# Splitting the later half of attention's probability product into high and low halves

**Trace summary.** The page is one execution under the profiler, slowest core; times in us unless marked ns, Lnnn a source line. Parts: engine busy times, 40 slices in busy tenths (PEclk is TensorE's granted clock), DMA queues, the critical chain, the costliest instruction groups (busy, mean ns, idle before and its releaser), DMA issues.

```text
span 740.3 us, 13863 instructions
## 1 busy us (share of the span) xinstructions
PE 713.6 (96%) x3111; PEld 481.7 (65%) x3111; DVE 603.2 (81%) x2705; ACT 392.2 (53%) x781; POOL 115.8 (16%) x92
## 2 busy tenths in 40 slices
PE   5699999999999998999999999999999999999997
PEld 4456666666666665687777776766666666666664
DVE  5899899999899965666666678979988999998963
ACT  3455455545555544675666666654544554554542
POOL 3212112112112100000000012112112112112100
PEclk9999999999999999999999999999999999999999
DMA  9767665566765550000000000555677766677770
GB/s 253 167 138 165 134 138 118 118 148 143 146 135 115 122 109 1 0 1 1 1 0 0 0 2 1 119 114 118 144 160 162 159 150 131 144 159 163 156 166 29
DMA packets 53522, 78.34 MB, mean 106 GB/s; under 512 B 5216, under 2 KB 19184, under 8 KB 53488
## 3 DMA queue, kind: packets, MB, share of 16 engines
q1 hardware_dynamic: 51280, 77.36, 48.2%
q10 hardware_dynamic: 2208, 0.59, 0.4%
HBM read 72.70 MB, written 5.24 MB: 105 GB/s over the span
## 4 chain that ended last, share of the span: by engine, by line
PE 80%; DVE 11%; ACT 4%; issue 4%; POOL 1%; DMA 0%; DVEq 0%; ACTq 0%; POOLq 0%
PE psum L1202 32%; PE psum L1145 10%; PE psum L1144 10%; PE psum L1146 10%; PE psum L1346 6%; PE psum L1182 3%; DVE nmax L1024 3%; PE psum L1210 2%; PE psum L1175 2%; PE psum L1335 2%; ACT shared L583 2%; PE psum L1359 2%; DVE zn L1038 1%; ACT wb L423 1%; DVE x_sb L1050 1%
## 5 line engine op out<-in xcount | busy, mean ns | idle before, releaser
L478 ACT ACTIVATE shared<-s_sb 128x512 f32<-128x512 f32 x288 | 181.7, 631 | 245.8 <-DVE s_sb L895 201.5
L1202 PE MATMUL psum<-shared,w_f 128*128 128x512 f32 x576 | 293.2, 593 | 0.0
L1144 PE MATMUL psum<-x_hi,w_hi 128*128 128x512 f32 x288 | 223.9, 777 | 0.5 <-DVE s_sb L895 0.4
L895 DVE SCALAR_TENSOR_TENSOR s_sb<-psum,wb 128x512 f32<-128x512 f32 x256 | 176.2, 689 | 41.1 <-PE psum L1146 35.5
L1202 PEld LDWEIGHTS psum<-shared,w_f 128*128 128x128 f32 x576 | 102.0, 189 | 23.3 <-issue 3.3
L1145 PE MATMUL psum<-x_lo,w_hi 128*128 128x512 f32 x288 | 114.7, 398 | 0.0
L1146 PE MATMUL psum<-x_hi,w_lo 128*128 128x512 f32 x288 | 114.1, 396 | 0.0
L1144 PEld LDWEIGHTS psum<-x_hi,w_hi 128*128 128x128 f32 x288 | 55.0, 191 | 69.3 <-issue 61.7
L1145 PEld LDWEIGHTS psum<-x_lo,w_hi 128*128 128x128 f32 x288 | 55.1, 191 | 64.8 <-issue 64.4
L379 POOL TENSOR_TENSOR roots<-powers,neg_half 128x8 f32<-128x8 f32 x28 | 45.9, 1638 | 204.6 <-DVE powers L875 204.6
L366 POOL TENSOR_TENSOR x_lo<-x_f,x_hi 128x512 fp32r<-128x512 f32 x32 | 41.9, 1310 | 168.7 <-ACT x_hi L423 168.7
(11 more groups left out here) (133 smaller groups left out, 1081.3 us busy)
## 6 DMA issues: line engine op xcount, KB each, us to landing
wb<-scratch SPq DMA_DIRECT2D x128, 512.0 KB, 8.5
out<-x_sb SPq DMA_DIRECT2D x16, 256.0 KB, 9.8
x_sb<-in_L_attn_x SPq DMA_DIRECT2D x4, 256.0 KB, 5.7
scratch<-wT SPq DMA_DIRECT2D x32, 32.0 KB, 1.9
w_raw<-in_L_ffn_W ACTq DMA_DIRECT2D x1, 512.0 KB, 5.2
w_raw<-in_L_ffn_W SPq DMA_DIRECT2D x1, 512.0 KB, 6.6
w_raw<-in_L_ffn_Ws ACTq DMA_DIRECT2D x1, 64.0 KB, 7.6
w_raw<-in_L_ffn_Ws SPq DMA_DIRECT2D x1, 64.0 KB, 6.4
```

The lines of the kernel that those rows point to most:

```text
L478: nc.scalar.activation(g_f[:, j % RING, :], s_sb[:, j % RING, :], ACT.Square).then_inc(F.sq_done, 1)
L895: ins = nc.vector.scalar_tensor_tensor(s_, h_, 0.0, wb[:, u, c, :], ALU.max, ALU.mult)
L1144: mm(out_, l_hi, r_hi, start=start, stop=False)
L1202: mm(o_ps[u], w2_f[:, c, :], g_f[:, j % RING, :], start=(c == 0), stop=(c == NCH - 1)).then_inc(F.down_done, 1)
```

**Timings so far.**

| | us |
|---|---|
| median of 3 runs | 742.59 (742.31 to 742.6) |
| the profiled execution, its own time | 742.01 |
| its span | 740.3 |
| busy: TensorE matmul (PE) | 713.6 (96%) |
| busy: TensorE weight load (PEld) | 481.7 (65%) |
| busy: VectorE (DVE) | 603.2 (81%) |
| busy: ScalarE (ACT) | 392.2 (53%) |
| busy: GpSimd (POOL) | 115.8 (16%) |
| last transposes of two successive batches begin, by the chain of waits | 330.14 and 353.85 |

**Computes.**

```python
x = L0_attn_x                                  # (8, 1024, 128) float32
x = x + 0.5 * ffn(layernorm(x), ...)           # 16 experts, top 4, and a shared one
x = x + attn(layernorm(x), Qw, Kw, Vw)
x = x + 0.5 * ffn(layernorm(x), ...)

def attn(x, Qw, Kw, Vw):
    Q, K, V = x @ Qw, x @ Kw, x @ Vw
    scores = einsum('bqd,bkd->bqk', Q, K) / sqrt(128) + causal_mask
    return einsum('bqk,bkd->bqd', softmax(scores), V)
```

**Modification.** For the later half of each batch's rows (`half == 1`), `mix` no longer multiplies fp32 tokens by fp32 probabilities. Each operand is held as a rounded high half and a low half, the rest, and three passes take the place of one product. `pT[1]`, copied by ScalarE as before, is now the high half of the probabilities; VectorE subtracts it from the transposed tile in PSUM (`pT_lo_part`) for row tiles 4 to 7. ScalarE rounds the tokens to `zn_hi` in two copies per batch, and POOL subtracts these from the tokens (`zn_lo_part`). Transposes that follow one of these row tiles in `tp_ps` now wait for VectorE's subtraction too, and so do the second feed-forward stage's first users of the buffer.

```diff
         chosen_root = sb("chosen_root", [P, TG, E])
         scw = sb("scw", [P, P // TG, TG])
         wT = sb("wT", [E * TG, P])
-        wb = sb("wb", [P, UN, NC, GT])
+        wb_r = sb("wb_r", [P, UN, NC, GT], F32R)
+        wb = wb_r[:].bitcast(F32)
         s_sb = sb("s_sb", [P, RING, GT])
 
         shared = sb("shared", [P, PR * S])
...
 
 
         pT = [w_raw[:, 0:HQ * HQ * P].rearrange("p (k q) -> p k q", k=HQ),
-              wb[:, 1].rearrange("p c n -> p (c n)")[:, 0:QT * HQ * P].rearrange("p (k q) -> p k q", k=QT)]
+              wb_r[:, 1].rearrange("p c n -> p (c n)")[:, 0:QT * HQ * P].rearrange("p (k q) -> p k q", k=QT)]
+        pT_lo = sb("pT_lo", [P, QT, HQ * P], F32R)
+        zn_hi = sb("zn_hi", [P, QT, D], F32R)
+        zn_lo = sb("zn_lo", [P, QT, D], F32R)
         uT = s_sb[:, AHEAD:AHEAD + 2, :]
 
         psum = ctx.enter_context(nc.psum_tensor("psum", [P, 8, 512], F32))
...
             def attention_inv(b):
                 inv_std(AT, b, a_mv[:, :, 1], a_rstd[:], [(AT.zn_done, 2 * b)])
 
+            def zn_lo_part(b, u, normalised):
+
+                pool.wait_ge(AT.zn_done, normalised)
+                for half in range(2):
+                    ks = slice(half * HQ, (half + 1) * HQ)
+                    pool.wait_ge(AT.znhi_done, 2 * b + half + 1)
+                    nc.gpsimd.tensor_tensor(zn_lo[:, ks, :], zn[:, u, ks, :], zn_hi[:, ks, :].bitcast(F32),
+                                            ALU.subtract).then_inc(AT.znlo_done, 1)
+
             def ffn(F):
                 def norm_root(g):
 
...
                         inv(2)
                     else:
                         attention_inv(B - 1)
+                        zn_lo_part(B - 2, (B - 2) % UN, 2 * B)
                         inv(2)
                         x_lo_part(0, 0)
                         norm_root(0)
                     x_lo_part(1, 1)
+                    if F is FF[1]:
+                        zn_lo_part(B - 1, (B - 1) % UN, 2 * B)
                     inv(3)
                     norm_root(1)
 
...
                 body(NG // UN - 1, True)
 
             ffn(FF[0])
-            with pool.Fori(1, B - 1) as b:
-                attention_inv(b)
+            with pool.Fori(0, B // UN - 1) as i:
+                for u in range(UN):
+                    b = i * UN + u
+                    attention_inv(b + 1)
+                    zn_lo_part(b, u, 2 * b + 4)
             ffn(FF[1])
 
 
...
                     wait(sc, A.out_done, 2 * (b - 1) + half + 1)
                     copy(uT[:, half, :], u_ps).then_inc(A.uT_done, 1)
 
+                def zn_hi_copy(b, u, half):
+                    ks = slice(half * HQ, (half + 1) * HQ)
+                    wait(sc, A.u_done, 2 * b)
+                    copy(zn_hi[:, ks, :], zn[:, u, ks, :]).then_inc(A.znhi_done, 1)
+
                 def exp(b, t, u):
                     m = QT * b + t
                     sc.wait_ge(A.max_done, m + 1)
...
                             exp(b, t, u)
                             if t == (3 if old else 2):
                                 q_hi_copy(b, u, 1, q_ps)
+                            if t in (HQ, HQ + 1):
+                                zn_hi_copy(b, u, t - HQ)
                             if t == 3 and old:
                                 uT_copy(b - 1, 1)
                             if t == 0 and old:
...
                     nc.vector.tensor_reduce(nmax[:, u, t:t + 1], sc_ps[t % 2][:, 0:(t + 1) * P], AX.X, ALU.max,
                                             negate=True).then_inc(A.max_done, 1)
 
+                def pT_lo_part(b, t):
+
+                    q0 = (t - HQ) * P
+                    v.wait_ge(A.pT_done, QT * b + t + 1)
+                    if t == HQ:
+                        wait(v, A.u_done, 2 * b)
+                    tt(pT_lo[:, 0:t + 1, q0:q0 + P], tp_ps[:, 0:(t + 1) * P].rearrange("p (k q) -> p k q", q=P),
+                       f32(pT[1][:, 0:t + 1, q0:q0 + P]), ALU.subtract).then_inc(A.pTlo_done, 1)
+
                 def stats(b, half):
                     norm_stats(A, a_bn, b * QT, range(half * HQ, (half + 1) * HQ))
 
...
                             if t == 5 and old:
                                 finish(b - 1, 1 - u, 1)
                             row_max(b, t, u)
+                            if t < 2 and old:
+                                pT_lo_part(b - 1, QT + t - 2)
+                            if t >= HQ + 2:
+                                pT_lo_part(b, t - 2)
                             if t == 0 and not old:
                                 close_ffn()
                                 v.wait_ge(FF[0].res_done, NG)
...
                     body(B // UN - 1, False, True)
 
                     b, u = B - 1, (B - 1) % UN
+                    pT_lo_part(b, QT - 2)
+                    pT_lo_part(b, QT - 1)
                     start_ffn(16)
                     finish(b, u, 0)
                     for c in range(AHEAD):
...
                     for n in range(PREP):
                         if k == (2, 4, 10, 17)[n]:
 
-                            pe.wait_ge(*((AT.pT_done, QT * (B - 2)), (F.sig_done, 1), (AT.pT_done, QT * (B - 1)), (AT.pT_done, QT * B))[n])
+                            pe.wait_ge(*((AT.pTlo_done, HQ * (B - 2)), (F.sig_done, 1), (AT.pTlo_done, HQ * (B - 1)), (AT.pTlo_done, HQ * B))[n])
                             xn_transpose(n, tr_ps)
                         if n < 3 and k == (3, 5, 11)[n]:
                             logits(n, n % UN, tr_ps)
...
 
                 def run(first_extra, last_extra):
                     if phase == 1:
-                        pe.wait_ge(AT.pT_done, QT * B)
+                        pe.wait_ge(AT.pTlo_done, HQ * B)
                     body(0, True, False, first_extra)
                     with pe.Fori(1, NG // UN - 1) as i:
                         body(i, False, False, nothing)
...
                     m = QT * b + t
                     pe.wait_ge(A.exp_done, m + 1)
                     wait(pe, A.pT_done, m)
+                    if t == 0 or t > HQ:
+                        wait(pe, A.pTlo_done, HQ * b + max(0, t - HQ))
                     if t == HQ and isinstance(b, int) and b >= B - 2:
                         pe.wait_ge(*((N1.sig_done, 2), (N1.wT_done, 1))[b - (B - 2)])
                     for k in range(t + 1):
...
 
                     last = (half + 1) * HQ
                     if k0 == 0:
-                        pe.wait_ge(A.pT_done, QT * b + last)
+                        if half == 0:
+                            pe.wait_ge(A.pT_done, QT * b + last)
+                        else:
+                            pe.wait_ge(A.znlo_done, 2 * b + 2)
+                            pe.wait_ge(A.pTlo_done, HQ * (b + 1))
                         wait(pe, A.uT_done, 2 * b + half)
                     for k in range(k0, k1):
                         q0 = max(0, k - half * HQ) * P
-                        ins = mm(u_ps[:, q0:], zn[:, u, k, :], pT[half][:, k, q0:], start=(k == 0), stop=(k == last - 1))
+                        if half == 0:
+                            ins = mm(u_ps[:, q0:], zn[:, u, k, :], pT[0][:, k, q0:], start=(k == 0), stop=(k == last - 1))
+                        else:
+                            ins = split3(u_ps[:, q0:], zn_hi[:, k, :], zn_lo[:, k, :], pT[1][:, k, q0:], pT_lo[:, k, q0:],
+                                         start=(k == 0), stop=(k == last - 1))
                     if k1 == last:
                         ins.then_inc(A.u_done, 1)
 
```

More of the change, by code:

```diff
@@ L93, in __init__ @@
         self.pT_done = sem("a_pT_done")
+        self.pTlo_done = sem("a_pTlo_done")
+        self.znhi_done = sem("a_znhi_done")
+        self.znlo_done = sem("a_znlo_done")
         self.u_done = sem("a_u_done")
```

**Predicted.** A batch's chain of about 23.7 us was taken as bound by TensorE and the pair VectorE and ScalarE in turns. The sum was 742.6 + 7 x 2 + 3, about 759 us, range 748 to 769.

**Outcome.** Slower: a run takes 4.4% more time than it did.

The change takes 775.86 us, median of 4 runs (773.13 to 776.63), against 742.47 us before: a ratio of 1.0443, 95% interval 1.0422 to 1.0463. It is 33 us slower. The profiled execution is the quickest of the four, 773.13 us with a span of 771.0 us, so the traces differ by 30.7 us and not by 33. One of the four executions of the run with routing ahead of the last subtraction took 1456.31 us and is left out of its ratio; its other three took 768.41 to 770.05 us.

What follows compares the result with a forecast made beforehand.

Steps and rivals of the forecast that it cites:

- the handover of the buffer: Transposes' shared PSUM buffer comes free only after copy and subtraction, so each batch's last transposes come about 2.7 us later.
- Less 0.9 us, that is +2 us a batch: Per batch, the later last transposes and perhaps 0.3 us of waiting, less TensorE's 0.9 us gain, net +2 us.
- in the last batch, which shares VectorE with routing, perhaps +3 us: In the last batch, where VectorE also does routing, the loss is perhaps 3 us instead of 2.
- The gain on TensorE: Later half's product falls from 5.60 us to about 4.6 in three split passes, gaining 0.9 us a batch, 7 over eight.
- the forecast's own proportion: TensorE's split product: 0.23 us per 512-column pass, so 3,328 columns in three passes come to an estimated 4.6 us.
- the wait of the next tile's transposes: On TensorE, the tile after the last transposes may wait 0.3 us more.
- The subtractions: VectorE subtracts four probability tiles of 640 to 1,024 columns: 0.86, 1.03, 1.20 and 1.37 us, 4.5 us a batch.
- The copy to zn_hi ahead of z_hi: ScalarE copies two more token halves, about 0.55 us each, the second just ahead of the z_hi copy on the chain.
- The other side: Subtractions fit VectorE's waits and the handover hides behind other products: the 7 us remain, ending near 736 us; faster 0.09.

**Why the prediction was wrong.**

The forecast was slower, 759 us with a range of 748 to 769. The measured 775.86 us lies above it. The direction and the handover of the buffer came out as forecast. Two steps failed. "Less 0.9 us, that is +2 us a batch" took off a gain that new waits used up: a batch took 2.88 us more. And "in the last batch, which shares VectorE with routing, perhaps +3 us" left out the order of VectorE's program there: the last two batches and what follows them took 12.3 us more, where the sum has 5.

By the traces 4.0 us come up to the start of batch 0's last transposes (the sum has 2), 14.4 in the next five batches (10) and 12.3 from there to the end (5). The median lies 2.7 us above the profiled execution of the change, and no trace shows what these are.

**What made it slower.** The main cause is VectorE's new subtraction of the probability tiles. With it and the waits for it left out, and all else of the change kept (the high half of the probabilities taken twice), the kernel took 742.36 us, a ratio of 1.0001 (0.9991 to 1.001) to the kernel before. It costs in two ways. In the steady batches it holds the one PSUM buffer of the transposes: with the same subtractions reading SBUF and the buffer free after ScalarE's copy, a batch took 24.32 us against 26.49 in the change and 23.61 before, so 2.17 of the 2.88 us go with the hold. In the last two batches VectorE has the routing of the next stage as well, and there its work and its order delay TensorE with or without the hold: batch 6 took 30.62 us in both cases, against 26.12 before. From batch 5's last transposes to the end the change takes 12.3 us more than before (327.8 against 315.5) and the run without the hold 15.7 us, with the granted clock at 0.65 and 0.51 in two stretches of 3 us of its batch 7, where the change has 1.00.

**The gain on TensorE: right in size, wrong in the sum.** The forecast put the split product at 0.9 us a batch faster and took all of it off. The products did get shorter: four products of 512 columns took 2.85 us of TensorE's order (367.33 to 370.18) against 3.44, and the other four 1.86 us (372.02 to 373.88) against 2.16, together 4.71 us for 5.60. (At 0.23 us for 512 columns the forecast's own proportion gives 4.5 us, not the 4.6 that it states.) But from the last transposes to the point where VectorE's residual add is released a batch took 13.46 us before (353.85 to 367.31) and 13.43 after (363.76 to 377.19). The gain was eaten by the wait of the next tile's transposes: the product began 3.80 us behind the last transposes (363.76 to 367.56) where it began 3.16 behind them before (353.85 to 357.01), 0.64 us later where the forecast allowed 0.3, and the first pass of TensorE behind the product ended 0.59 us after it (373.88 to 374.47) instead of 0.28 (364.31 to 364.59). With the product put back to plain fp32 and all added work kept, a batch took 27.14 us, 0.65 more. So most of the gain exists, but only against the same load.

**The handover: right.** The forecast had the subtraction of tile 4 stand behind the row maximum, the transposes of tile 5 wait for it, and the last transposes come 2.7 us later. From the residual add to the last transposes the stretch grew from 10.17 us (343.68 to 353.85) to 12.96 (377.19 to 390.15), by 2.79: 1.70 up to the transposes of tile 5 (349.01 before, 384.22 after) and 1.09 behind them. The forecast's terms for the two, 350.8 less 349.0 and 1.2, add up to 3.0 and not to its 2.7. The subtractions, put at 4.5 us a batch by proportion, measured 0.82, 0.96, 1.09 and 1.22 us, 4.1 in all. The copy to zn_hi ahead of z_hi was charged at about half a microsecond: with the two copies exchanged the period fell by 0.52 us and the kernel took 770.33 us.

**The batch: +2 forecast, +2.9 measured.** The step that failed is "Less 0.9 us, that is +2 us a batch". From the last transposes to the residual add nothing is left of the 0.9, and the handover's 2.8 us stay.

**The last batches: the largest miss.** The forecast gave 2 us for batch 6 and "perhaps +3 us" for the last. The traces show 12.3 us for both and what follows them. It saw that routing shares VectorE, and stopped there. Three things are missing in it:
- The routing shares both batches. With the subtractions there cut to four columns the kernel took 766.05 us, 9.8 us less, and batch 6 took 28.08 us instead of 30.62.
- The subtraction of the last tile stands ahead of a routing step in VectorE's program and waits 2.3 us for ScalarE's copy of the last transposes, so the routing weights come at 507.02 us, 4 us behind the start of the last transposes; before they were made 0.6 us ahead of it. With the two exchanged the kernel took 769.95 us, and the end behind the last transposes returned to 263.86 us (before: 263.14; the change: 268.06).
- The granted clock fell there. Behind TensorE's wait of 3.3 us for these weights it was 0.50 and 0.59 in two stretches of 3 us, and a split pass of 512 columns followed its neighbour after 0.43 us (508.03 to 508.46) instead of 0.23.

**The other side** was put at 736 us if the subtractions fitted into VectorE's waits. Even without any subtraction the kernel took 742.36 us, 23.49 us a batch against 23.61 before. That the split's gain and the copy ahead of z_hi cancel there would fit; no run took the copy away without the subtraction.

**What stays open.** How far the 9.8 us of the run with short subtractions are VectorE's time itself and how far they are clock lost behind its waits was not separated; its trace, of its slowest execution, shows 5.3 us against the quickest of the change, with the clock at 0.50 and 0.54 in two stretches of 3 us. Nor is it known why the first batch lost more than a later one (4.0 us up to its last transposes, 0.5 of them ahead of attention, against 2.88).

**What to carry to other kernels.**

A second reader of a buffer that the next producer needs puts its own duration, and its place in its engine's queue, between two steps of the producer: price that against the gain before pricing the work itself. A gain on one engine is to be taken off only in the stretch where that engine, and no new wait, sets the end; here 0.9 us was gained and 0.6 of it waited for at once. And where the program changes from one stage to the next, read the order of each engine's instructions there anew: a step that costs 3 us a batch in the middle cost 12 us over the last two batches and what follows them.

**What the runs showed of the hardware.**

**The clock after a wait.** In the change TensorE was idle for 2.78 us until 479.57 and went on at a granted clock of 1.00 (477 to 483 us); it was idle for 3.32 us until 507.33 and ran at 0.50 from 507 to 510 us, the lower of the clock's two levels (1.2 of 2.4 GHz). In the run with the routing first the same wait of 2.78 us, until 479.43, was followed by granted clocks of 0.62 and 0.81 in the two stretches from 480 to 486 us. The same wait of the same length cost the clock in one execution and not in the other. A shorter wait was followed by a fall too: with the subtractions of the last two batches cut to four columns TensorE was idle for 1.72 us until 476.05, and the clock was 0.50 from 477 to 480 us. In the first two traces it was back at 1.00 in the stretches from 513 and from 486 us, with TensorE busy for the whole 3 us of the stretch before.

**VectorE and POOL on SBUF.** With both operands in SBUF the subtraction of 640 columns took longer than that of 768. VectorE's groups in the run without the hold, 310 to 440 us:

```profile
L1062 DVE TENSOR_TENSOR pT_lo<-wb_r 128x640 fp32r<-128x640 f32 x5 | 6.0, 1193 | 0.0
...
L1062 DVE TENSOR_TENSOR pT_lo<-wb_r 128x768 fp32r<-128x768 f32 x5 | 4.7, 943 | 0.0
```

The shorter one starts at 400.89 us in that run, while POOL makes its own subtraction, as its timeline shows:

```profile
400.14 3.08 POOL L369 TENSOR_TENSOR zn_lo<-zn,zn_hi 128x512 fp32r<-128x512 f32 x2 [8.90 <-DVE zn L1076]
```

In the change, where one operand of VectorE's subtraction comes from PSUM, 640 columns took 0.82 us beside the same POOL work (409.12 to 411.61), and POOL's pair took 2.49 us instead of 3.08. The Trainium skill, "SBUF — State Buffer", section "Who interferes with whom", says that a VectorE instruction with two SBUF inputs contends with a GpSimd instruction that reads SBUF, and one with at most one SBUF input outside the two-port modes does not; the traces agree, with 1.19 against 0.82 us. It makes the run without the hold a little dearer than the hold alone would tell, by 0.37 us a batch of VectorE's time.
